# A transformer tower on one core: new instruction orders and a third bank for the attention

## What was changed

The PSUM bank that nothing used becomes a third bank of `A`, and tables give each score block, transposed block, half of the turned `h` and half of the context its bank. Every engine's list of a step is put in another order. On PE the context of entry t moves to the start of step t+1, and the two products `up(.., 1, ..)` follow it into the next step; `scores(2)` stands ahead of `turn_probs(0)`, and the second half's `turn_h` ends the step. DVE's list starts in the middle of PE's step and ends with the first three score blocks of the next entry. `whole` and the high part, which were one pair on ACT, become two calls with semaphores of their own. The products that are computed stay as they are. The diff is cut: of the lists of ACT and DVE the removed lines are left out, and of SP's list all.

```diff
...
-    A, F, G_BANK, O_BANK = PS[0:2], PS[2:6], PS[6], PS[7]
+    A, F, O_BANK = (PS[0], PS[1], PS[6]), PS[2:6], PS[7]
+    SCORE_BANK, TURN_BANK, H_BANK, CONTEXT_BANK = (0, 2, 1, 2), (0, 1, 1, 2), (0, 2), (0, 1)
+    SCORE_PLACE, MAX_PLACE, EXP_PLACE = (1, 2, 3, 4), (1, 2, 3, 4), (1, 2, 3, 4)
+    DIVIDE_PLACE, TURN_PLACE, HI_PLACE, LO_PLACE = (1, 2, 3, 4), (1, 2, 3, 4), (1, 2, 3, 4), (1, 2, 3, 4)
...
+                def low(n, b, c):
+                    pool.wait_ge(whole_ready[n], HC * b + c + 1)
+                    pool.wait_ge(hi_ready[n], HC * b + c + 1)
+                    if n == 0 and c == 0 and not first(b):
+                        pool.wait_ge(xt_here[1], DMA * b)
+                    to, high = (("x_lo", "x_hi"), ("y_lo", "y_hi"))[n]
+                    G.tensor_tensor(W[to][:, c, :], W["whole"][:, c, :], W[high][:, c, :], ALU.subtract)\
...
+                if u is not None:
+                    norm(u, 1, 1)
+                    low(1, u, 0)
+                    low(1, u, 1)
+                if a is not None:
+                    norm(a, 0, 0)
+                    low(0, a, 0)
+                    norm(a, 0, 1)
+                if t is not None:
+                    norm(t, 1, 0)
+                if a is not None:
+                    low(0, a, 1)
...
+                def scores(b, i):
+                    pe.wait_ge(x_hi_ready, HC * b + HC)
+                    pe.wait_ge(x_lo_ready, HC * b + HC)
+                    if i == 0 and not first(b):
+                        pe.wait_ge(h2_ready, HC * b - 1)
+                    if i == 1:
+                        pe.wait_ge(h_kept, HC * b + 2)
+                    if i == 2 and not first(b):
+                        pe.wait_ge(h2_ready, HC * b)
+                    if i == 3:
+                        pe.wait_ge(exp_ready, LC * b + 2)
                     rows = slice(i * P, (i + 1) * P)
-                    bank = A[min(i, 1)][:]
...
+                def turn_probs(b, i):
+                    pe.wait_ge(probs_ready, LC * b + DIVIDE_PLACE[i])
+                    if i == 0:
+                        pe.wait_ge(exp_ready, LC * b + 1)
+                    if i == 1:
+                        pe.wait_ge(exp_ready, LC * b + 3)
+                    if i == 2:
+                        pe.wait_ge(p_lo_ready, LC * b + 2)
+                    if i == 3:
+                        pe.wait_ge(exp_ready, LC * b + 4)
...
+                    if c == 0 and not final(b):
+                        pe.wait_ge(x_whole_ready, HC * b + 3)
+                    if c == 1:
+                        pe.wait_ge(p_lo_ready, LC * b + 3)
+                    bank = A[CONTEXT_BANK[c]][:]
...
+                if u is not None:
+                    context(u, 0)
+                    context(u, 1)
+                if v is not None:
+                    up(v, 1, 0)
+                    up(v, 1, 1)
+                if t is not None:
+                    scores(t, 0)
+                    scores(t, 1)
                 if v is not None:
                     down(v, 0)
                 if t is not None:
-                    turn_probs(0)
-                    scores(2)
-                if u is not None:
-                    router(0)
-                    router(1)
-                if t is not None:
-                    turn_probs(1)
-                if t is not None:
-                    scores(3)
-                    turn_probs(2)
-                if u is not None:
-                    up(0, 0)
+                    scores(t, 2)
+                    turn_probs(t, 0)
+                    scores(t, 3)
+                if u is not None:
+                    router(u, 0)
+                    router(u, 1)
+                if t is not None:
+                    turn_probs(t, 1)
+                if u is not None:
+                    up(u, 0, 0)
                 if a is not None:
-                    turn_h(0)
+                    turn_h(a, 0)
+                if t is not None:
+                    turn_probs(t, 2)
+                    turn_probs(t, 3)
+                if u is not None:
+                    up(u, 0, 1)
                 if v is not None:
                     down(v, 1)
-                if t is not None:
-                    turn_probs(3)
-                if u is not None:
-                    up(0, 1)
                 if a is not None:
-                    turn_h(1)
-                if t is not None:
-                    context(0)
-                if u is not None:
-                    up(1, 0)
-                if t is not None:
-                    context(1)
-                if u is not None:
-                    up(1, 1)
+                    turn_h(a, 1)
...
+                def whole(n, b, c):
+                    if n == 0 and c == 0 and not early(b, 2):
+                        act.wait_ge(y_lo_ready, HC * b - 3)
+                    if n == 0 and c == 1 and not early(b, 2):
+                        act.wait_ge(y_lo_ready, HC * b - 2)
+                    if n == 1 and c == 0 and not final(b):
+                        act.wait_ge(x_lo_ready, HC * b + 3)
+                    if n == 1 and c == 1 and not final(b):
+                        act.wait_ge(x_lo_ready, HC * b + 4)
+                    normalised(n, b, c, "whole").then_inc(whole_ready[n], 1)
...
+                def high(n, b, c):
+                    if not first(b):
+                        if n == 0:
+                            act.wait_ge(xt_here[0], DMA * b)
+                        else:
+                            act.wait_ge(yt_here[c], DMA * b)
+                    normalised(n, b, c, ("x_hi", "y_hi")[n]).then_inc(hi_ready[n], 1)
...
                 if t is not None:
+                    exp(t, 0)
+                    exp(t, 1)
+                    probs_hi(t, 0)
+                    exp(t, 2)
+                    probs_hi(t, 1)
+                    exp(t, 3)
+                if u is not None:
+                    gap_exp(u)
+                    silu(u, 0, 0)
+                if t is not None:
+                    probs_hi(t, 2)
                 if a is not None:
+                    keep_h(a, 0)
+                if t is not None:
+                    probs_hi(t, 3)
                 if a is not None:
+                    high(0, a, 0)
+                    whole(0, a, 0)
+                    whole(0, a, 1)
+                if u is not None:
+                    silu(u, 0, 1)
                 if a is not None:
+                    high(0, a, 1)
+                    keep_h(a, 1)
+                if t is not None:
+                    high(1, t, 0)
+                    whole(1, t, 0)
+                if u is not None:
+                    silu(u, 1, 0)
+                    silu(u, 1, 1)
                     warm_exp()
+                if t is not None:
+                    whole(1, t, 1)
+                    high(1, t, 1)
...
                 if t is not None:
+                    row_max(t, 3)
+                if u is not None:
+                    top_two(u)
+                if t is not None:
+                    probs_lo(t, 1)
+                    divide(t, 3)
                 if a is not None:
+                    x_moments(a, 0)
+                if u is not None:
+                    top_places(u)
+                if t is not None:
+                    probs_lo(t, 2)
+                    probs_lo(t, 3)
+                if u is not None:
+                    gate(u)
                 if v is not None:
                     result(v, 1)
+                if a is not None:
+                    x_moments(a, 1)
+                if u is not None:
+                    gated(u, 0, 0)
+                if t is not None:
+                    add_context(t, 0)
+                    y_moments(t, 0)
+                if u is not None:
+                    gated(u, 0, 1)
+                if t is not None:
+                    add_context(t, 1)
+                    y_moments(t, 1)
+                if u is not None:
+                    gated(u, 1, 0)
+                    gated(u, 1, 1)
+                if a is not None:
+                    row_max(a, 0)
+                    row_max(a, 1)
+                    divide(a, 0)
+                if u is not None:
+                    result(u, 0)
+                if a is not None:
+                    row_max(a, 2)
+                    divide(a, 1)
+                    probs_lo(a, 0)
+                    divide(a, 2)
...
```

More of the change, by code:

```diff
@@ L581, in tower @@
     gate_chain = sem("gate_chain")
+    act_held = sem("act_held")
     dve_held = sem("dve_held")
@@ L588, in row, with early, first, final @@
         return W["rows"][:, bass.ds(b, 1), c, :].rearrange("p o l -> p (o l)")
+    def early(b, n):
+        return isinstance(b, int) and b < n
+    def first(b):
+        return early(b, 1)
+    def final(b):
+        return isinstance(b, int) and b == B - 1
     def run(engine, step):
@@ L611, in store, with turn_gated @@
                                  row(b, c)).then_inc(stored, DMA)
```

(158 more changed lines are left out.)

121 lines of the change are left out of this document (36 added, 85 removed).

## The program it belongs to

```python
def _L0_attn_ref(x):
    scores = jnp.einsum('bci,bcj->bij', x, x)
    weights = jax.nn.softmax(scores, axis=-1)
    return jnp.einsum('bij,bcj->bci', weights, x)
...
def reference(x, ...):
    h = _L0_tok_ref(C, log_dt, log_w_real, w_imag, 512)
    h = h + _L0_attn_ref(_layernorm(h, axis=-1))
    h = h + _L0_ffn_ref(_layernorm(h, axis=-1), router_w, w1, w2, w3)
    return h
```

## Baseline

| what | us |
|---|---|
| time, median of 3 runs | 1146.73 (1146.15 to 1150.39) |
| the profiled execution's own time | 1142.94 |
| its span in the profile | 1141.1 |
| PE busy | 937.7 (82%) |
| DVE busy | 830.6 (73%) |
| ACT busy | 675.1 (59%) |
| POOL busy | 393.0 (34%) |

### Its profile

One profiled execution on the slowest core, in us unless ns is written; L12 is line 12 of the kernel. 1 busy time (PEld: TensorE's weight loads), 2 busy tenths in 40 slices (PEclk: granted clock), 3 DMA queues, 4 the chain that ended last, 5 costly groups with the idle time before them and its releaser, 6 DMA issues.

```text
span 1141.1 us, 20377 instructions
## 1 busy us (share of the span) xinstructions
PE 937.7 (82%) x5313; PEld 520.9 (46%) x5376; DVE 830.6 (73%) x2222; ACT 675.1 (59%) x1141; POOL 393.0 (34%) x617
## 2 busy tenths in 40 slices
PE   0049999578888888988898889889888988898885
PEld 0049989234444444444444444444444444444442
DVE  7989999356677777767776777677677777777773
ACT  5536666456556666666666666566666666665652
POOL 1436666633223333333332333233233323333311
PEclk9999999789899999999999999999999999999998
DMA  1002221933433333333333333333333333333323
GB/s 33 0 28 66 66 65 52 118 86 84 93 93 92 92 92 92 92 92 92 92 92 92 92 92 92 92 92 92 92 96 97 92 92 92 98 95 85 99 74 83
DMA packets 237167, 95.52 MB, mean 84 GB/s; under 512 B 215392, under 2 KB 224992, under 8 KB 237152
## 3 DMA queue, kind: packets, MB, share of 16 engines
q1 hardware_dynamic: 227664, 92.20, 30.1%
q0 software_dynamic: 9488, 3.15, 2.4%
HBM read 15.09 MB, written 16.78 MB: 28 GB/s over the span
## 4 chain that ended last, share of the span: by engine, by line
PE 34%; ACT 14%; DVE 13%; issue 10%; POOL 6%; DMA 1%; SPq 1%; ACTq 1%; POOLq 0%; DVEq 0%
PE bank L803 6%; PE bank L774 5%; PE bank L776 5%; PE bank L775 5%; DVE stats L950 4%; ACT probs L863 4%; PE bank L64 4%; PE bank L738 3%; POOL scale L692 3%; ACT L898 3%; PE bank L739 3%; PE bank L740 3%; ACT x_hi L888 2%; ACT y L888 2%; DVE h_t L1013 2%
## 5 line engine op out<-in xcount | busy, mean ns | idle before, releaser
L803 PE MATMUL bank<-up,yt 128*128 128x512 bf16 x961 | 234.7, 381 | 3.4
L690 POOL TENSOR_SCALAR scale<-moments 128x1 f32<-128x1 f32 x128 | 28.4, 222 | 547.4 <-DVE moments L953 544.6
L518 PE MATMUL mix<-p,q 128*128 128x128 f32 x512 | 103.2, 284 | 78.4 <-DVE q L475 78.4
L803 PEld LDWEIGHTS bank<-up,yt 128*128 128x128 f16 x1024 | 100.4, 98 | 108.0 <-issue 1.7
L64 PE MATMUL bank<-ident,probs 128*128 128x128 f32 x512 | 86.3, 294 | 73.6 <-DVE probs L964 71.9
L1005 DVE SCALAR_TENSOR_TENSOR hidden<-bank,gates,silu 128x128 bf16<-128x128 f32 x512 | 140.7, 342 | 4.4 <-ACT silu L873 4.4
L868 ACT ACTIVATE p_hi<-bank 128x512 f16<-128x512 f32 x128 | 76.3, 596 | 88.4 <-PE bank L64 84.4
L863 ACT ACTIVATE probs<-bank,neg_max 128x512 f32<-128x512 f32 x128 | 86.7, 679 | 64.0 <-DVE neg_max L957 64.0
L814 PE MATMUL bank<-down,hidden_t 128*128 128x512 bf16 x512 | 121.1, 379 | 2.8 <-DMA hidden_t<-hidden 2.8
L738 PE MATMUL bank<-x_hi 128*128 128x512 f16 x256 | 104.7, 409 | 16.4 <-POOL x_lo L705 7.3
L518 PEld LDWEIGHTS mix<-p,q 128*128 128x128 f32 x512 | 78.7, 194 | 83.8 <-issue 83.7
(11 more groups left out here) (147 smaller groups left out, 1758.7 us busy)
## 6 DMA issues: line engine op xcount, KB each, us to landing
out<-h_t SPq DMA_DIRECT2D x64, 256.0 KB, 2.2
h<-h_t SPq DMA_DIRECT2D x31, 512.0 KB, 2.9
c<-in_c SPq DMA_DIRECT2D x128, 64.0 KB, 2.2
up<-in_w POOLq DMA_DIRECT2D x16, 128.0 KB, 6.2
down<-in_w POOLq DMA_DIRECT2D x1, 1024.0 KB, 10.6
yt<-y SPq DMA_TRANSPOSE x64, 2.8
hidden_t<-hidden SPq DMA_TRANSPOSE x64, 2.7
xt_hi<-x_hi SPq DMA_TRANSPOSE x32, 2.7
```

The lines of the kernel that those rows point to most:

```text
L518: last = nc.tensor.matmul(PS[2 * p + s][:, h * P:(h + 1) * P], W[term][s][:, h, :, :].rearrange("p a1 a0 -> p (a1 a0)"), W["p"][p][:, :, s ...
L803: last = mm(F[2 * half + w][:], W["yt"][:, c, 0, k, :], W["up"][:, k, half, w, :], start=(k == 0), stop=(k == LC - 1))
```

## Expected

PE was taken to bound the tower, its 28.0 us step falling to about 26 once the 2.2 us wait went; 2.1 us times 31 steps is 65 us, so 1147 goes to about 1080 us, range 1052 to 1125.

## On the chip

The kernel now needs 5.6% less time.

The kernel after took 1083.47 us (median of 4 runs, 1078.98 to 1087.31) against 1147.38 us before (median of 4 runs, 1146.15 to 1150.39): a ratio of 0.9438, with a 95% interval of 0.9397 to 0.9479. The profiled execution was the slowest of the four, 1087.31 us, with a span of 1085.5 us; the one before took 1142.94 us, with a span of 1141.1 us.

The account below looks back on a forecast made before the run.

Parts of the forecast that it names:

- The step forecast: PE's step in the tower: from 28.0 us to about 26 us.
- PE's filled hole: PE's 2.2 us wait for the first divided score block, with the third score block (1.3 us) put ahead of the first transpose.
- PE sets the end, and once in each step it stands still: In the tower PE bounds the kernel; a 28.0 us step holds some 24 us of PE work and one 2.2 us wait.
- price of 2.2 us for the wait: PE's wait for the first divided score block, 25 times in 700 us, was said to cost 2.2 us each time.
- the wait would vanish: PE's 2.2 us wait for the first divided score block was expected to go.
- The new waits: On PE, at the later score blocks and the turned y: some 0.5 us.
- half of the slow-clock stretches: Stretches after PE's idle wait with matmuls 0.42 us apart instead of 0.21; about half were expected to vanish.
- the context was moved ahead of the scores: On PE, the previous entry's context (5.2 us) ahead of the scores gives divided blocks and normalised x more time.
- The forecast gain: 2.1 us in each of 31 tower steps, 65 us in all.
- The way that was named to a slower kernel: Context to router, 9 to 11 us against 10.7 of PE work; a 3 us PE wait gives about 1170 us; slower 0.10.

## Afterwards

### Why the prediction was right, and its reason only in part

The time forecast was 1080 us in a range of 1052 to 1125, and 1083.47 us was measured. The step forecast was 26 us, and 25.6 us came.

The main cause of the gain is a shorter ring through all engines, not PE's filled hole: a step fell from 27.7 to 25.6 us at the full clock. Before, the ring went from the sum of the second context half over y's norm and the transfer that turns y to the second half of the router on PE (435.03 to 445.71 us, 10.7 us), and from there over the router's sums and the second low part (of the second transposed block) on DVE to the third turn, over the norm of the next x to the context and its sum (417.99 to 435.03 us, 17.0 us). These are rows of the kernel before:

```profile
417.99 0.36 PE L787 MATMUL bank<-router_parts,yt 128*128 128x24 bf16 x8 [0.42 <-DMA yt<-y]
...
419.68 0.68 DVE L970 TENSOR_TENSOR p_lo<-bank,p_hi 128x512 f16<-128x512 f32 x1
...
420.06 0.38 PE L740 MATMUL bank<-x_hi,x_lo 128*128 128x512 f16 x1
...
420.51 0.63 PE L64 MATMUL bank<-ident,probs 128*128 128x128 f32 x4
```

The third turn (420.51) needs the bank that the second low part frees, and it starts 0.15 us behind that part's end. The way through PE's hole, over the first exponential, the first turn and the third and fourth score blocks, meets the ring at this same turn: the fourth block's last matmul starts at 420.06, and by the usual 0.21 us between starts the turn could have begun some 0.2 us earlier. The profile's own chain of the kernel before is drawn through the hole, from the first turn to the third, so close are the two:

```profile
415.43 0.66 PE bank L64 x4
...
420.51 0.64 PE bank L64 x4
```

That is why the hole could be filled without a gain: with the third score block ahead of the first turn and an earlier table load, and nothing else moved, the kernel took 1144.04 us against 1145.74 us, with the same step of 27.7 us.

After, the ring goes from the turned y over the second turn, ACT's list with a table load, DVE's list with the gates, the sum of the first context half, y's norm, ACT's list again and the transfer to the next turned y: 600.36 to 625.99 us. The way through the hole is shorter than that only because the third score block stands ahead of the first turn: with this alone undone a step took 26.15 us and the kernel 1099.37 us. So 16 us of the gain hang on filling the hole, and some 47 us are there without it.

The gain needs the lists of all engines: PE's new list with the old lists elsewhere took 1152.88 us, and the new lists elsewhere with PE's old one 1320.85 us. Which single moves shortened the ring was not tried, nor the third bank alone. By PE's lists alone, a score block of 1.3 us and a product of 1.7 us no longer stand between the router and the sum; that this is what shortened the ring is argued, not shown.

Point by point:

- "PE sets the end, and once in each step it stands still" was the step that failed, and with it the price of 2.2 us for the wait. With the wait of the kernel before filled from both sides, by the third score block and by an earlier table load, the kernel took 1144.04 us: the wait reappeared as 2.7 us at the router. With the kernel after and three of four gate-placing operations of DVE left out, it took 1040.24 us, though PE's work was the same. That a forecast from PE's idle time found the right size was luck: the ring happened to shorten by 2.1 us, near the 2.2 us of the wait.
- That the wait would vanish was right. The new waits were estimated at 0.5 us, at the later score blocks and the turned y, and measured at 1.06 us for the turned y and 0.2 us for a gated product.
- That half of the slow-clock stretches would go was too cautious: in the steady steps all went, and the granted clock is 1.00. The mean step before was 28.2 us against 27.7 us at the full clock, so by estimate about 0.5 us per step, 15 us of the gain, goes with the clock.
- That the context was moved ahead of the scores, and so gave them more time, was a misreading. The lists repeat: a context at the end of one step and a context at the start of the next are the same place in time. The real moves on PE were the third and fourth score blocks, the third and fourth turns and two products; the others were the orders on ACT, DVE, GpSimd and the transfer queue.
- The forecast gain, 2.1 us in each of 31 steps, had no term for the ends. Between the two profiled executions start and end took back 17.2 us: 11.5 us because GpSimd issued 15 weight loads ahead of the norm of the first entry's second half (with the issue moved behind that half, the kernel took 1070.22 us), and 5.7 us at the end, which no run took apart. The steps gained 72.8 us, more than the forecast 65, so that two errors of opposite sign partly cancelled; the medians ended 63.9 us apart.
- The way that was named to a slower kernel, the one from context to router, is, with the norm of y and its transfer, part of the ring that now sets the step; PE waits 1.06 us there, not the 3 us that would have made it slower.

### What to carry to other kernels

In a software pipeline with a fixed list on each engine, the longest wait of the busiest engine need not be the price of the step. Follow the chain for one whole step until it comes back to the same operation; what lies on that ring costs its full time, and filling a hole beside it moves the wait to the next meeting point. Where two such ways are almost equally long, as here, a view of the chain shows only one of them, and both must become shorter before anything is won. Reordering lists pays when it takes foreign work out of the ring on all engines at once, and a list that repeats must be compared as a circle, with start and end counted by themselves.

### What the runs showed of the hardware

DVE's gate-placing operations, 8 elements wide, take 0.29 us each, but in the kernel after one of the four in each step takes 1.28 us. The first of these rows is the kernel before, the second the kernel after (shortest, median and longest in ns, 400 to 1000 us); below them is the slow one in the step that was shown above, with GpSimd's subtraction:

```profile
L997 DVE TENSOR_SCALAR picked<-expert_ids,index_f,weight x84: 281/285/292, 425.1 to 989.4; 128x8 f32<-128x8 f32 x84
```

```profile
L1035 DVE TENSOR_SCALAR picked<-expert_ids,index_f,weight x96: 279/290/1283, 402.2 to 993.2; 128x8 f32<-128x8 f32 x96
```

```profile
607.60 1.28 DVE L1035 TENSOR_SCALAR picked<-expert_ids,index_f,weight 128x8 f32<-128x8 f32 x1
607.70 1.16 POOL L713 TENSOR_TENSOR x_lo<-whole,x_hi 128x512 f16<-128x512 f32 x1 [1.71 <-ACT whole L905]
```

The slow operation ends at 608.88 us, and the subtraction at 608.86. Before, the four took 0.87 us beside an operation of GpSimd on one element per partition (425.14 us, 0.57 us long), and none was slow; after, the four take 1.87 us. The Trainium skill, SBUF — State Buffer, section "SBUF: two separate sides", says that VectorE and GpSimd share a port pair as an exclusive lock: against a VectorE operation in a 2-port mode or with two SBUF inputs, the one that starts first holds the pair for its whole instruction, and the other waits. The trace agrees in that the wait lasts to the end of GpSimd's instruction, although the profile has DVE's start 0.1 us ahead; whether this operation is of the kinds that the page names, no run here shows. As the four lie on the ring, up to 1.0 us of the new step is this, an estimate from 1.87 and 0.87 us.

The granted clock was 0.96 from 700 to 800 us in the kernel before, where PE waited up to 2.2 us once in each step and matmuls started 0.42 us apart in some stretches. From 600 to 800 us it was 1.00 in the kernel after, and in the kernel with the first turn put back ahead of the third score block, where PE waited up to 1.06 and 1.3 us in each step. What made the clock fall was not tried by itself.
